# Weighted means of an attention kernel as one step over four column groups

## The diff under test

The weighted means are issued as one step of 16 products, with j running over all four column groups; the step waits for the last of the four exponentials (both pieces of s = 1). In half-steps with light layer 1 the step stands where the second part stood, after the first maxima; the part ahead of the projection goes. In half-steps with light layer 0 the step stands where the first part stood, and the turn of rows (`turn_rows`), which stood between the parts, follows it.

```diff
-            def weighted(p, a, n, part):
+            def weighted(p, a, n):
 
-                pe.wait_ge(exp_done[p], c8(n, a, 1, part))
+                pe.wait_ge(exp_done[p], c8(n, a, 1, 1))
                 for g in range(2):
                     for s in range(2):
-                        for j in (2 * part, 2 * part + 1):
+                        for j in range(4):
                             ins = pe.matmul(ps[32 * j:32 * j + 32, 4 * p, g * N:(g + 1) * N], va[p][:, s, 4 * g + j, :],
                                             pT[p][:, s, 2 * j + g, :], start=(s == 0), stop=(s == 1))
-                if part == 1:
-                    ins.then_inc(o_ps[p], 1)
+                ins.then_inc(o_ps[p], 1)
...
                     turn(lp, 0, xh[lp], xT_ps[lp])
-                    if heavy:
-                        weighted(hp, ha, hn, 0)
                     project(lp, 1, lnum)
                     for s in range(2):
                         for i in range(2):
                             max_scores(lp, 1, lnum, s, i)
                         if heavy and s == 0:
-                            weighted(hp, ha, hn, 1)
+                            weighted(hp, ha, hn)
...
                     if heavy:
-                        weighted(hp, ha, hn, 0)
+                        weighted(hp, ha, hn)
                         if ha == 0 and not first(hn):
                             turn_rows(hp, hn - 1)
-                        weighted(hp, ha, hn, 1)
```

## The computation

```python
q, k, v = (qkv[0], qkv[1], qkv[2])                      # b, 8 heads, 164, 16
attn = jnp.einsum('bhqd,bhkd->bhqk', q, k) * SCALE
attn = jax.nn.softmax(attn, axis=-1)
out = jnp.einsum('bhqk,bhkd->bhqd', attn, v)            # the weighted means
out = jnp.transpose(out, (0, 2, 1, 3)).reshape(b, n, c)
return out @ Wproj.T + bproj
```

## Where the time went without the edit

| what | value |
|---|---|
| median of 3 runs | 3090.7 us (3090.38 to 3091.99) |
| profiled execution | 3092.16 us, span 3090.5 us |
| mean granted TensorE clock | 0.883 |
| TensorE busy | 2571.4 us (83%) |
| VectorE busy | 1723.3 us (56%) |
| ScalarE busy | 1012.6 us (33%) |
| weighted means (L614), busy | 316.2 us in 4096 instructions |
| share of L614 in the chain that ended last | 10% |

### Profiler output for the unedited kernel

The page is one execution under the profiler, slowest core; times in us unless marked ns, Lnnn a source line. Parts: engine busy times, 40 slices in busy tenths (PEclk is TensorE's granted clock), DMA queues, the critical chain, the costliest instruction groups (busy, mean ns, idle before and its releaser), DMA issues.

```text
span 3090.5 us, 57960 instructions
## 1 busy us (share of the span) xinstructions
PE 2571.4 (83%) x19616; PEld 2207.4 (71%) x19616; DVE 1723.3 (56%) x5227; ACT 1012.6 (33%) x1887; POOL 1538.4 (50%) x1759
## 2 busy tenths in 40 slices
PE   4568888888888888888888888888499999999970
PEld 3457767777767777777777777777388888888860
DVE  3357766777677766777777777677412121221219
ACT  0023344334433343334333333334222222222210
POOL 0225555555555555555555555555534545445440
PEclk8778988888888988898888898889699999999995
DMA  6900000000000000000000000000032323323217
GB/s 182 231 22 13 11 14 13 16 10 11 12 15 11 10 11 10 13 8 9 8 12 10 8 9 9 13 8 8 14 91 80 93 78 91 87 79 102 82 58 198
DMA packets 161733, 135.90 MB, mean 44 GB/s; under 512 B 45974, under 2 KB 132692, under 8 KB 161704
## 3 DMA queue, kind: packets, MB, share of 16 engines
q1 hardware_dynamic: 67016, 80.24, 8.9%
q10 hardware_dynamic: 53184, 43.16, 5.5%
q0 software_dynamic: 41504, 12.13, 2.2%
HBM read 85.58 MB, written 71.29 MB: 51 GB/s over the span
## 4 chain that ended last, share of the span: by engine, by line
PE 44%; DVE 20%; issue 17%; POOL 8%; DMA 5%; ACT 4%; SPq 2%; DVEq 1%; POOLq 1%; ACTq 0%
PE ps L555 13%; PE ps L614 10%; POOL choice_y L1017 6%; PE ps L565 6%; PE ps L623 4%; DMA choice_y<-rt,eu 4%; PE ps L595 4%; DVE rt L1218 3%; DVE mx L1130 3%; PE ps L568 2%; DVE qkb L1226 2%; PE ps L604 2%; PE ps L542 2%; DVE qm L1271 2%; ACT qkb L825 1%
## 5 line engine op out<-in xcount | busy, mean ns | idle before, releaser
L555 PE MATMUL ps<-qm,keys 128*82 128x164 f32 x4096 | 728.1, 331 | 81.4 <-DVE qm L1271 81.4
L555 PEld LDWEIGHTS ps<-qm,keys 128*82 128x82 f32 x4096 | 622.8, 167 | 116.3 <-issue 77.6
L784 ACT ACTIVATE big<-ps 82x656 f32<-82x656 f32 x512 | 363.8, 711 | 782.5 <-PE ps L555 782.5
L1017 POOL DMA_INDIRECT choice_y<-rt,eu x384 | 366.7, 955 | 404.8 <-DVE rt L1324 303.2
L1130 DVE TENSOR_REDUCE mx<-ps 82x4 f32<-82x656 f32 x512 | 411.8, 835 | 174.6 <-PE ps L595 168.1
L971 POOL DMA_INDIRECT slots_x<-x,scu x256 | 367.3, 1435 | 111.2 <-issue 111.2
L871 ACT ACTIVATE big<-ps,b1c 128x656 f32<-128x656 f32 x256 | 206.7, 807 | 558.2 <-PE ps L736 558.2
L747 PE MATMUL ps<-spare,big 128*128 128x128 f32 (+1 forms) x3072 | 365.2, 277 | 1.5 <-DVE rt L1324 1.5
L747 PEld LDWEIGHTS ps<-spare,big 128*128 128x128 f32 (+1 forms) x3072 | 335.0, 176 | 15.9 <-issue 1.8
L736 PE MATMUL ps<-keys,spare 128*128 128x328 f32 x1024 | 328.5, 469 | 17.6 <-DVE keys L1300 15.5
L1309 DVE TENSOR_SCALAR em<-number 128x5 f32<-128x5 f32 x64 | 11.0, 172 | 574.3 <-DMA choice_y<-rt,eu 574.1
(11 more groups left out here) (144 smaller groups left out, 3479.4 us busy)
## 6 DMA issues: line engine op xcount, KB each, us to landing
spare<-in_w SPq DMA_DIRECT2D x128, 256.0 KB, 2.6
slots_x<-zeros ACTq DMA_DIRECT2D x4, 5289.0 KB, 51.0
spare<-slots_x SPq DMA_DIRECT2D x64, 322.5 KB
choice_y<-zeros ACTq DMA_DIRECT2D x32, 328.0 KB
store<-in_x SPq DMA_DIRECT2D x64, 108.0 KB
choice_y<-rt,eu POOLq DMA_INDIRECT x384
big<-choice_y ACTq DMA_DIRECT2D x16, 320.0 KB
spare<-choice_y ACTq DMA_DIRECT2D x16, 320.0 KB
```

What stands on the lines that cost most here:

```text
L555: ins = pe.matmul(bank(p, j, HALF, g * N, (g + 1) * N), keys[p][:, j, g, s * HALF:(s + 1) * HALF], qm[p][:, g, :], start=True, stop=True)
L784: act.activation(pT[p][:, s, 4 * half:4 * half + 4, :].rearrange("p (b g) n -> p b (g n)", b=2), R[p][0:HALF, 2 * half:2 * half + 2, 0:2 * ...
L1017: pool.indirect_dma_start(choice_y[:, :], bass.IndirectOffsetOnAxis(ap=eu[p][0:m, c:c + 1], axis=0), ey[p][0:m, c, :], None, bounds_check= ...
```

## A guess before measuring

TensorE and short VectorE and ScalarE exchanges alternate on the path, weighted means included. 0 + 0.6 + 2 x 0.5 = 1.6 us a pair, times 32, is 51 us: 3040, less a little taken off, 3044 us, range 3008 to 3082.

## Measured

Faster: a run takes 2.1% less time than it did.

The changed kernel takes 3028.18 us (median of 4 runs, 3025.34 to 3028.96) against 3091.23 us (the three runs of the kernel before and a fourth): a ratio of 0.9785, 95% interval 0.9773 to 0.9797, or 63 us less.

What follows compares the result with a forecast made beforehand.

Steps and rivals of the forecast that it cites:

- The price of the step: Thirty-two weighted-means instructions on four column groups together: estimated 1.4 us, against 1.90 us for two parts back to back.
- Light layer 1, 0.5 us a half-step: Projection starts 0.6 us earlier, the step behind the first maxima costs 0.1 more: 0.5 us saved, twice in a pair.
- Light layer 0, 0.6 us a pair: One half-step saves nothing; in the other the maxima's turn starts near 1521.45 instead of 1522.04: 0.6 us saved.
- The way to slower: 0.5 us pause ahead of each projection brings half clock, doubling its 1.38 us: 88 us lost, near 3128 us; chance 0.11.
- The way to no change: Round of four no denser than back-to-back parts, 1.90 us, taking 0.5 us from each of four half-steps; chance 0.08.

## Afterwards

### Why the prediction was right, and where its sum was off

The forecast was 3044 us in a range of 3008 to 3082 us, by 1.6 us saved in each of 32 pairs of images; measured were 3028.18 us and 1.97 us. The main cause of the gain is what the forecast named first: products on four column groups run at the same time, so the 32 instructions of a step take 1.33 us instead of 1.90 in one piece or 1.31 + 1.31 in two. The trace shows the rounds: in the new step four instructions, one for each group, start within 0.02 us and the next four 0.14 us later, where two started before; a part and a step both have eight rounds. With everything else as changed and only the order put back to groups 0 and 1, then 2 and 3, the step took 1.90 us and the kernel 3083.62 us. With the change in the half-steps with light layer 1 alone it took 3031.46 us, and there with the old order 3083.36 us. Half clock below means the lower of the two levels of TensorE's granted clock (1.2 for 2.4 GHz).

- **The price of the step** was estimated at 1.4 us, from the reading that each column group has eight instructions to run in one old part as in the whole new step. It was 1.33 us. The reading holds, though not the reason given for the 0.1 us on top, that loads go one after another: the 32 weight loads of 0.11 us each span 1.00 us, so they overlap, and the last group of a round starts only 0.02 us after the first. Without the adding of one product to another, two groups still took 1.90 us, so it is the number of groups in the round, not a wait for the sum, that sets it. The Trainium skill, "TensorE: Matmul & The Clock Gate", Part 3 on packing small matmuls, says that products on different 32-column tiles run concurrently, with 2.38 times the speed for three column tiles at N = 512. The trace agrees in kind; its own gain, a round of four groups for two groups and then two, is 1.90 / 1.33 = 1.43.
- **Light layer 1, 0.5 us a half-step**, was right in mechanism and too small. The projection starts 0.59 us earlier behind the turn (0.94 for 1.53 us), as the forecast had it (0.6), and the step behind the first maxima grew by 0.02 us instead of the 0.1 set aside. Changed alone, these half-steps became 0.75 and 0.99 us shorter, and one of unchanged code 0.20. The rest beyond 0.6 goes with the clock: the time at half clock fell from 15.57 to 13.66 us in a pair. That 0.59 us ahead of the projection is real only with the round of four: in the old order the step took 1.90 us there, the stretch from projection to maxima's turn grew from 7.49 to 8.27 us, and only 8 us of the kernel's gain were left.
- **Light layer 0, 0.6 us a pair**, is the term that failed, though locally it was even larger. (Its start of the step, 1519.75, should read 1519.72 by its own working, which changes nothing.) In the half-step with the turn of rows, 12.97 us replace 13.81 where the clock stays full, 0.84 us less. But in every second pair the clock now falls to half behind the maxima's turn that opens it, and it takes 14.37 us. With the half-step ahead of it (light layer 0, heavy layer 1) put back to the two parts that fall was gone and this half-step took 12.96 us each time, but two later ones of unchanged code grew by 0.60 and 0.31 us and the kernel took 3029.35 us. Net this term gave nothing that can be measured: 3028.18 us with it and 3031.46 us without, with overlapping intervals. Alone it made the kernel slower, 3101.9 us, a ratio of 1.0022 (1.0008 to 1.0036), with 18.80 us at half clock in a pair.
- **The way to slower**, that the new pause ahead of the projection brings the half clock into the projections, did not come: they kept 1.38 us, and half clock in a pair went from 15.57 to 15.26 us. The forecast rightly feared the clock but looked for it in the projections; it came behind the denser step in light layer 0. Ahead of that step stands a pause of 0.39 us; with the same pause and the old order (1.90 us) no such fall showed, so the pause alone does not bring it.
- **The way to no change**, a round no denser than the parts back to back (1.90 us), is excluded by the 1.33 us. Its price, 2.0 us in a pair, was fair: the kernel with that order took 3083.62 us, 55 us or 1.7 us a pair more than the changed one, though still 8 us under the kernel before.

That the sum came near is luck in part, because two errors had opposite signs: 0.6 us a pair that the clock took back, and about 0.7 us a pair too little for light layer 1.

Left open is what decides at which point the clock falls. That something takes back later what a shorter half-step saves was seen in three kernels: the changed one, the one with the change in light layer 0 alone, and the one with two parts put back. Three kernels of unlike half-steps (3028.18, 3029.35 and 3031.46 us) take 122.88 us in two pairs to within 0.01 us, and three with the two-group order (3083.62, 3083.36 and, without the adding, 3089.64 us) 126.29 us to within 0.02, so the pair time moves between few values and local savings do not add up one by one. No run held the clock fixed, so that the clock, and not another wait, accounts for all of it is argued from half-steps of equal code.

### What to carry to other kernels

Where products use 32 columns of the array, let the innermost loop go round all four column groups, and price the wait for more inputs against it: where the step had to wait here, 0.39 + 1.33 us took the place of 1.90 us in one piece or of 1.31 + 1.31. That paid locally, but all of the kernel's gain that can be told apart came from the half-steps where the step did not have to wait. A part that only fills a pause of another engine is not free if its work could be done more densely elsewhere; price both orders. Where the granted clock goes up and down within a repeated stretch, compare whole periods and not the half-step that was changed, since a local saving may be taken back in a half-step whose code did not change.

### What the runs showed of the hardware

Products on different column groups overlap, and each group takes its next instruction 0.14 us after the last (each lasts 0.30 us, with 82 rows, 32 columns and 164 results wide, at full clock). Sixteen instructions over two groups took 1.31 us, thirty-two over four groups 1.33 us.

Two runs differed by 0.86 us in one half-step of each pair (13.82 against 12.96 us, the one with the two old parts, the other with the new step) and yet both took 61.44 to 61.45 us a pair, with 13.66 and 13.65 us at half clock. The shorter one had 1.24 us less half clock in the half-step that follows, worth 0.05 us, and 1.23 us more in the next two, which cost 0.91 us. The whole change came to the same time over two pairs, 60.34 and 62.55 us in turn. So equal time at half clock is not equal cost: it counts by the work on which it falls. The eight score products took 1.31 us at full and 2.45 us at half clock; in the longer one the 1.51 us at half clock in that following half-step fell on four short products (0.80 us) and a wait of 0.76 us for VectorE's last maxima.

A shorter step on TensorE can go with more half clock or with less: the denser step in light layer 0 alone raised it from 15.57 to 18.80 us in a pair, and in light layer 1 alone the same step went with a drop to 13.66 us.
